# Maximum passes of two heads as a pair on the two row halves of TensorE

### What is the reference?

```
xn = layernorm(x)
q, k, v = xn @ Wq.T, xn @ Wk.T, xn @ Wv.T
q, k = rope(rms_norm(q)), rope(rms_norm(k))
scores = einsum('bhqd,bhkd->bhqk', q, repeat(k, 4))
attn = softmax(scores)
out = einsum('bhqk,bhkd->bhqd', attn, repeat(v, 4))
x = x + out @ Wo.T + ffn(xn)
```

### What does the change do?

Maximum tiles of the main stage are numbered anew: tile `i` belongs to pair `i // 2`, and the two tiles of a pair are the same query tile of two neighbouring heads. A pair is issued in even slots, both tiles one after the other: the even head's on rows 0 to 63 of the array, the odd head's on rows 64 to 127. Each contracts over 64 rows, high part of q by high part of k, where before a tile contracted over 128 rows, (high and low part of q) by high part of k. For this the odd heads hold their high part in rows 64 to 127 of `q_split` and their low part in rows 0 to 63; the even heads are as before. The copy of the high parts becomes one transfer for each head. Group 1, whose maxima lie partly in group 0's slots, has its own list of slots; its first four tiles use the 64-row form on one half. There are 118 pairs in all.

```diff
@@ -47,9 +47,7 @@
            11: ("out_turn", 1), 12: ("turn", 2), 13: ("out", 0), 14: ("ffn2", 0)}
 
 ROW_1_SLOT = 5
-MAX_DONE_0 = 13
-MAX_TWICE_1 = (5, 6, 7)
-MAX_HI = 3
+PAIRS_1 = {0: (1, 6), 1: (1, 7), 2: (2, 0), 4: (2, 1), 5: (2, 2), 7: (2, 3), 8: (2, 4), 10: (2, 5), 12: (2, 6), 14: (2, 7)}
 
 
 
@@ -58,8 +56,8 @@
            8: [("turn", 1, 2)], 9: [("xn_turn", 1)], 10: [("lora", 0)], 11: [("lora", 1)], 13: [("turn", 2, 0)],
            14: [("turn", 2, 1), ("maxrow", 1, 0)], 15: [("turn", 2, 2)]}
 GROUP_0_MAX = {0: [(0, 6), (0, 7)], 2: [(0, 8), (0, 9)], 3: [(0, 10), (0, 11)], 4: [(0, 12), (0, 13)],
-               5: [(0, 14), (0, 15)], 8: [(1, 0), (1, 1)], 9: [(1, 2)], 10: [(1, 3)], 11: [(1, 4), (1, 5)],
-               12: [(1, 6), (1, 7)], 13: [(1, 8)], 14: [(1, 9), (1, 10)], 15: [(1, 11), (1, 12)]}
+               5: [(0, 14), (0, 15)], 8: [(1, 0)], 9: [(1, 1), (1, 2)], 10: [(1, 3)]}
+GROUP_0_PAIRS = {11: (1, 2), 12: (1, 3), 14: (1, 4), 15: (1, 5)}
 
 
 def block_of(b, g):
@@ -89,16 +87,20 @@
     return [use for use in uses if not absent.get(use[0]) and not (last and g == 3 and use == ("maxrow", 0))]
 
 
-def max_tiles(b, g, s):
+def max_pair_at(b, g, s):
 
     n = b * GROUPS + g
     if n == 1:
-        twice = sum(t < s for t in MAX_TWICE_1)
-        first = n * SLOTS + MAX_DONE_0 + s + twice
-        tiles = [first, first + 1] if s in MAX_TWICE_1 else [first]
-    else:
-        tiles = [(n + 1) * SLOTS + s]
-    return [(i // SLOTS, i % SLOTS) for i in tiles if i < B * GROUPS * SLOTS]
+        return PAIRS_1.get(s)
+    return (n + 1, s // 2) if s % 2 == 0 and n + 1 < B * GROUPS else None
+
+
+def max_tile_of(m, i):
+
+    if m == 0:
+        return i // NT, i % NT
+    pair = i // 2
+    return 2 * (pair // NT) + i % 2, pair % NT
 
 
 class Use:
@@ -363,9 +365,11 @@
 
                 sp.wait_ge(hi_ready, HI_0[pair] if m == 0 else m * 6 + 2 * pair + 4)
                 if m:
-                    sp.wait_ge(hi_copied[pair], 16 * m)
-                sp.dma_start(q_split[m % GROUPS][0:64, 2 * pair:2 * pair + 2, :].bitcast(F32),
-                             q_hi[m % GROUPS][0:64, 2 * pair:2 * pair + 2, :].bitcast(F32)).then_inc(hi_copied[pair], 16)
+                    sp.wait_ge(hi_copied[pair], 32 * m)
+                for odd in range(2):
+                    head, rows = 2 * pair + odd, slice(64 * odd, 64 * odd + 64)
+                    sp.dma_start(q_split[m % GROUPS][rows, head, :].bitcast(F32),
+                                 q_hi[m % GROUPS][0:64, head, :].bitcast(F32)).then_inc(hi_copied[pair], 16)
 
             copy_hi(0, 0)
             copy_hi(0, 1)
@@ -696,25 +700,25 @@
                 lo = NQK - P if j == 0 else (j - 1) * P
                 turn4(u, lambda t: rotated[parity][:, t, lo:lo + P])
 
-            def max_tile(m, s):
-
+            def max_pair(m, p):
 
                 slot = m % GROUPS
-                if s % 8 == (MAX_HI if m == 1 and s < 8 else 0):
-                    pe.wait_ge(hi_copied[s // 8], m * 16 + 16)
-                    if m == 1:
-                        for j in ((0, 1), (2,))[s // 8]:
-                            read(pe, early["turn", 1, j])
-                wait(pe, max_done, m * SLOTS + s - 1)
-                nc.tensor.matmul(max_ps[s % 2][:], q_split[slot][:, s // NT, (s % NT) * P:(s % NT + 1) * P],
-                                 k_hi[slot][:], start=True, stop=True).then_inc(max_full, 1)
-
-            def max_tile_hi(m, s, rounded):
-
-                head, rows = s // NT, slice((s % NT) * P, (s % NT + 1) * P)
+                if p % NT == 0 or (m == 1 and p == 2):
+                    pe.wait_ge(hi_copied[p // NT], 32 * (m + 1))
+                pe.wait_ge(max_done, m * SLOTS + 2 * p)
+                for odd in range(2):
+                    head, c = max_tile_of(m, 2 * p + odd)
+                    half_array = slice(64 * odd, 64 * odd + 64)
+                    nc.tensor.matmul(max_ps[odd][:], q_split[slot][half_array, head, c * P:(c + 1) * P],
+                                     k_hi[slot][half_array, :], start=True, stop=True).then_inc(max_full, 1)
+
+            def max_tile_hi(m, i, rounded):
+
+                head, c = max_tile_of(m, i)
+                rows = slice(c * P, (c + 1) * P)
                 pe.wait_ge(hi_ready, 6 * m + rounded)
-                wait(pe, max_done, m * SLOTS + s - 1)
-                nc.tensor.matmul(max_ps[s % 2][:], q_hi[m][0:64, head, rows], k_hi[m][0:64, :], start=True,
+                wait(pe, max_done, m * SLOTS + i - 1)
+                nc.tensor.matmul(max_ps[i % 2][:], q_hi[m][0:64, head, rows], k_hi[m][0:64, :], start=True,
                                  stop=True).then_inc(max_full, 1)
 
             def first_max_tile(s):
@@ -742,12 +746,12 @@
                 elif c == 0 and hd % 2 == 0:
                     pe.wait_ge(max_placed, n * 32 + 32 + 8 * hd)
                 if n == 0 and s == 0:
-                    pe.wait_ge(hi_copied[0], 16)
+                    pe.wait_ge(hi_copied[0], 32)
                     pe.wait_ge(hi_ready, 4)
                     read(pe, early["turn", 0, 1])
                     read(pe, early["turn", 0, 0])
                 if n == 0 and s == 8:
-                    pe.wait_ge(hi_copied[1], 16)
+                    pe.wait_ge(hi_copied[1], 32)
                     pe.wait_ge(early_turn_read, 1)
                 wait(pe, exp_done, n * SLOTS + s - 1)
                 keys = slice(c * P, (c + 1) * P)
@@ -850,10 +854,10 @@
                 for m, tile in GROUP_0_MAX.get(s, []):
                     if m == 0:
                         first_max_tile(tile)
-                    elif tile < MAX_HI:
-                        max_tile_hi(1, tile, 3)
                     else:
-                        max_tile(m, tile)
+                        max_tile_hi(1, tile, 3 + tile % 2)
+                if s in GROUP_0_PAIRS:
+                    max_pair(*GROUP_0_PAIRS[s])
                 if s == 1:
                     first_max_row(1)
                 if s >= NT:
@@ -905,8 +909,9 @@
                     score_tile(n, g, s)
                     for what, arg, u in uses_at(b, g, s):
                         scratch_work(b, g, what, arg, u)
-                    for m, tile in max_tiles(b, g, s):
-                        max_tile(m, tile)
+                    at = max_pair_at(b, g, s)
+                    if at:
+                        max_pair(*at)
                     hd = s // NT - 1
                     if hd >= 0:
                         pv_tile(n * HG + hd, g, hd, s % NT)
@@ -965,14 +970,16 @@
                 else:
                     for k in range(2):
                         head = 2 * j - 2 + k
-                        last = nc.vector.tensor_tensor(q_split[slot][64:128, head, :], ps[64 * k:64 * k + 64, :],
+                        last = nc.vector.tensor_tensor(q_split[slot][64 - 64 * k:128 - 64 * k, head, :],
+                                                       ps[64 * k:64 * k + 64, :],
                                                        q_hi[slot][0:64, head, :].bitcast(F32), ALU.subtract)
                 last.then_inc(scratch_free[u.bank], 1)
 
-            def reduce_max(m, s):
-                slot = m % GROUPS
-                dve.wait_ge(max_full, m * SLOTS + s + 1)
-                nc.vector.tensor_reduce(neg_max[slot][:, s:s + 1], max_ps[s % 2][:], AX.X, ALU.max,
+            def reduce_max(m, i):
+                head, c = max_tile_of(m, i)
+                column = head * NT + c
+                dve.wait_ge(max_full, m * SLOTS + i + 1)
+                nc.vector.tensor_reduce(neg_max[m % GROUPS][:, column:column + 1], max_ps[i % 2][:], AX.X, ALU.max,
                                         negate=True).then_inc(max_done, 1)
 
             def normalise(head, hd, parity):
@@ -1090,7 +1097,8 @@
             reduce_max(0, 7)
             dve.wait_ge(hi_ready, 6)
             for k in range(2):
-                last = nc.vector.tensor_tensor(q_split[0][64:128, 2 + k, :], pv_ps[1][64 * k:64 * k + 64, :],
+                last = nc.vector.tensor_tensor(q_split[0][64 - 64 * k:128 - 64 * k, 2 + k, :],
+                                               pv_ps[1][64 * k:64 * k + 64, :],
                                                q_hi[0][0:64, 2 + k, :].bitcast(F32), ALU.subtract)
             last.then_inc(early_turn_read, 1)
             scale_weights(0)
@@ -1107,6 +1115,10 @@
                     normalise(s // NT - 2, s // NT - 2, 0)
                 for m, tile in GROUP_0_MAX.get(s, []):
                     reduce_max(m, tile)
+                if s in GROUP_0_PAIRS:
+                    m, pair = GROUP_0_PAIRS[s]
+                    reduce_max(m, 2 * pair)
+                    reduce_max(m, 2 * pair + 1)
                 for use in GROUP_0.get(s, []):
                     if use[0] == "turn":
                         split(early[use], use[1], use[1], use[2])
@@ -1166,8 +1178,10 @@
                     if s % NT == 0:
                         hd = s // NT - 2
```

(6 more changed lines are left out.)

### Where does the old version spend its time?

How to read it: one execution, slowest core, us unless ns; L and a number is a source line. 1 busy time by engine, 2 the same in 40 slices (tenths; PEclk the granted TensorE clock), 3 DMA queues, 4 the chain that set the end, 5 groups by cost and what they waited for, 6 DMA issues and landing times.

```text
span 571.9 us, 9719 instructions
## 1 busy us (share of the span) xinstructions
PE 550.5 (96%) x3690; PEld 487.2 (85%) x3690; DVE 386.0 (67%) x778; ACT 319.3 (56%) x623; POOL 283.6 (50%) x171
## 2 busy tenths in 40 slices
PE   3899899999999999999999999999999999999995
PEld 2567799898989989898899989899899989889894
DVE  6996799667767676767666587676657777665322
ACT  4657467565565746556554645757454664736341
POOL 4797928648184563817457381845638283000000
PEclk9989999999999999999999999999999999999998
DMA  7111110000010000100001000100001000100000
GB/s 207 23 52 37 56 38 2 20 19 20 20 38 20 0 20 20 38 20 20 19 1 38 20 20 19 38 20 1 20 19 39 19 20 20 18 21 1 20 1 18
DMA packets 11151, 15.25 MB, mean 27 GB/s; under 512 B 1409, under 2 KB 8353, under 8 KB 11105
## 3 DMA queue, kind: packets, MB, share of 16 engines
q1 hardware_dynamic: 11104, 14.63, 11.1%
HBM read 5.05 MB, written 1.05 MB: 11 GB/s over the span
## 4 chain that ended last, share of the span: by engine, by line
PE 92%; DVE 4%; ACT 1%; DMA 1%; issue 1%; SPq 0%; DVEq 0%
PE pv_ps L768 37%; PE score_ps L754 13%; PE score_ps L755 10%; PE max_ps L709 10%; PE scratch_ps L682 7%; PE scratch_ps L885 2%; PE scratch_ps L896 2%; PE scratch_ps L688 2%; PE scratch_ps L690 2%; PE scratch_ps L689 2%; PE scratch_ps L789 1%; PE scratch_ps L791 1%; PE scratch_ps L790 1%; DMA xn_t<-w_proj 1%; PE max_ps L717 1%; DVE neg_max L975 1%
## 5 line engine op out<-in xcount | busy, mean ns | idle before, releaser
L768 PEld LDWEIGHTS pv_ps<-v_one,probs 128*128 128x128 f32 x2048 | 267.3, 191 | 17.1 <-issue 4.2
L546 ACT ACTIVATE probs<-score_ps 128x512 f32<-128x512 f32 x256 | 152.7, 596 | 220.8 <-PE score_ps L755 220.4
L975 DVE TENSOR_REDUCE neg_max<-max_ps 128x1 f32<-128x512 f32 x256 | 174.3, 687 | 128.8 <-PE max_ps L709 124.1
L768 PE MATMUL pv_ps<-v_one,probs 128*128 128x65 f32 x2048 | 256.1, 268 | 0.0
L754 PE MATMUL score_ps<-q_split,k_hi 128*128 128x512 f32 x256 | 122.5, 478 | 0.0
L709 PE MATMUL max_ps<-k_hi,q_split 128*128 128x512 f32 x237 | 107.6, 459 | 0.0
L755 PE MATMUL score_ps<-q_hi,k_lo 65*128 65x512 f32 x256 | 101.4, 396 | 0.0
L453 POOL TENSOR_TENSOR rotated<-raw 128x1280 f32<-128x1280 f32 x12 | 27.9, 2322 | 99.1 <-ACT v_one L512 99.1
L461 POOL TENSOR_TENSOR rms_rs<-sum_eps,minus_half 128x20 f32<-128x20 f32 x15 | 53.1, 3543 | 1.2
L709 PEld LDWEIGHTS max_ps<-k_hi,q_split 128*128 128x128 f32 x237 | 44.5, 189 | 9.0 <-issue 3.1
L968 DVE TENSOR_TENSOR q_split<-scratch_ps,q_hi 64x512 fp32r<-64x512 f32 x62 | 42.8, 690 | 11.1 <-ACT q_hi L526 10.5
(11 more groups left out here) (117 smaller groups left out, 648.6 us busy)
## 6 DMA issues: line engine op xcount, KB each, us to landing
q_split<-q_hi SPq DMA_DIRECT2D x32, 256.0 KB, 3.0
out_tok<-x SPq DMA_DIRECT2D x5, 256.0 KB, 3.3
out<-out_tok SPq DMA_DIRECT2D x4, 256.0 KB, 3.8
xn_t<-w_proj SPq DMA_DIRECT2D x1, 576.0 KB, 6.9
h<-x SPq DMA_DIRECT2D x2, 256.0 KB, 3.5
o_tok<-wo SPq DMA_DIRECT2D x1, 512.0 KB, 3.5
q_hi<-max_row SPq DMA_DIRECT2D x31, 4.0 KB
o_tok<-qweights SPq DMA_DIRECT2D x1, 384.0 KB, 5.2
```

Source lines behind the costliest of these rows:

```text
L546: nc.scalar.activation(probs[s // NT % 2][:, s % NT, :], score_ps[s % 2][:], ACT.Exp).then_inc(exp_done, 1)
L768: last = nc.tensor.matmul(pv_ps[hd % 2][:, c * 65:(c + 1) * 65], probs[hd % 2][:, kc, c * P:(c + 1) * P], v_one[slot][:, kc, :], start=(kc ...
L975: nc.vector.tensor_reduce(neg_max[slot][:, s:s + 1], max_ps[s % 2][:], AX.X, ALU.max, negate=True).then_inc(max_done, 1)
```

### How long did it take before?

| | before |
|---|---|
| time, median of 3 (lowest to highest) | 574.16 us (573.96 to 581.22) |
| the profiled execution's own time | 573.66 us |
| its span | 571.9 us |
| TensorE matmul busy | 550.5 us, 96%, 3690 records |
| TensorE weight load busy | 487.2 us, 85% |
| VectorE busy | 386.0 us, 67% |
| ScalarE busy | 319.3 us, 56% |
| GpSimd busy | 283.6 us, 50% |
| share of TensorE on the chain that ended last | 92% |

### Faster or slower?

Change in run time: +3.8%.

The changed kernel takes 602.68 us, median of four runs (597.88 to 628.0), beside 574.22 us for the kernel before. The ratio is 1.0383, 95% interval 1.0249 to 1.0516: slower. It leaves out the two runs of the changed kernel above 600 us, whose mean granted TensorE clock was lower (0.972 and 0.936, against 0.991 in the other two). The profiled execution took 597.88 us, with a span of 596.1 us against 571.9.

The account below looks back on a forecast made before the run. The prediction took TensorE, busy 96% of the span, to bound the kernel. Each pair would cost about 0.69 us against 0.47, so 0.22 us times 118, about 26 us, gave 600 us, range 585 to 616.

Parts of the forecast that it names:

- TensorE sets the time: Where the change acts, TensorE is busy 96% of the span, so its gain or loss goes almost wholly into the end.
- The surcharge: At each 64-row pass: leaving and re-entering the full array costs 0.29 us, plus about 0.1 us estimated at the entry.
- Two overlapping streams: In each pair: 0.23 us for one stream, 0.05 to 0.1 for the second start and load; about 0.69 us with surcharge.
- 0.22 forecast: Loss forecast for each of 118 pairs: about 0.69 us for a pair, against 0.47 us for two full-array passes.
- VectorE's two reductions: In even slots VectorE gets both reductions; its 1.4 us fits in two slots of about 1.6 us, so nothing added.
- The smaller copies to the row halves: Copies to the row halves were claimed not to sit on the path; no time was added for them.
- Full clock: TensorE was taken to have full clock through the main stage; no clock loss was added.
- total of about 26 us: Whole loss forecast over the main stage's pairs: 0.22 us times 118, giving 600 us.
- rival forecast of 547 us: Switching costs nothing with both halves in use: 118 passes of 0.23 us fall away, about 27 us; faster by over 2%: 0.09.

### Why was the prediction right?

A group's work is cut into 16 slots of about 2 us, and the pairs stand in even slots. The main cause of the loss is the price of switching TensorE from the whole array to a half and back, about 0.39 us each time; the overlap of a pair's two passes gives back 0.23 of it, so 0.167 us is lost for each of 118 pairs, 19.7 of the 24.2 us. The price was told apart by one row: with each single maximum pass of the kernel before on 64 rows, every slot grew by 0.38 to 0.40 us; with the same pass on 65 rows, no slot grew by more than 0.01, and the run at nearly full clock took 572.49 us against 571.49 to 579.17 for the kernel before. With both passes of a pair put back to all 128 rows, and all else as changed, a group of 16 slots took 34.23 us, against 35.62 changed and 34.01 before; the whole took 577.14 us in its run at the highest mean clock (0.994), against 597.88 (0.991) for the changed kernel.

- **TensorE sets the time, so a gain or loss on it goes into the end: right.** Its busy time grew by 24.8 us and the span by 24.2 us; the matmuls' records stayed the same in number.
- **The surcharge belongs to leaving and re-entering the full array, 0.29 us behind the pass and about 0.1 at its entry: right in cause and sum, by luck in the split.** The trace after shows the weight loader idle for 0.17 us before a pair and 0.25 us behind it, with nothing in the profile that it waits for, where before the next weights were loaded while the pass streamed. Between 65 and 64 rows, with the same work ahead, the entry grew by 0.18 us, the start-to-start time of the pass by 0.10 and of the product behind it by 0.10: 0.38 together, but 0.20 and not 0.29 from the pass on. The forecast had set a 64-row pass behind transposes (1.34 us to the next score pass) against a full pass right behind a score pass (1.05); behind transposes the full pass takes 1.12. What that put 0.09 too high was put 0.08 too low at the entry. The Trainium skill, in "TensorEngine Tiling (Array Packing)", Key Properties, says that changing the tiling mode drains TensorE; by that rule each pair would lose time at both its edges, and the trace agrees, with those two idle gaps. The price measured here was 0.39 us.
- **Two overlapping streams cost one stream and 0.05 to 0.1 us for the second: the size was too high.** From a pair to the next score pass is 1.35 us, from a single 64-row pass 1.34. With both passes on the same half, the slots of pairs grew by 0.22 to 0.23 us, but for slot 12. So overlap is whole, to 0.01 us. It saves 0.23 us a pair against 0.39 us for the switch: 0.395 us more in an even slot, 0.228 less in an odd one, 0.167 us lost for each pair instead of the 0.22 forecast, and 118 x 0.167 = 19.7 us instead of 26. The Trainium skill, in "TensorEngine Tiling (Array Packing)", Theoretical Speedup, gives a speedup of up to 2 for a dimension of at most 64. Here that holds for the streams alone: two passes took 0.47 us on the full array, and the pair 0.23 us and the switch.
- **VectorE's two reductions fit in two slots, so nothing was added: wrong by 3.0 us.** The reductions do fit, but in slot 10 they stand, with a sum of squares, ahead of the step that frees a scratch bank, and slot 12's transposes wait for that bank about 0.27 us in eleven groups. With that step moved ahead, slot 12 fell from 2.71 to 2.43 us.
- **The smaller copies to the row halves aren't on the path: right.** Their number doubled to 64, each half as large, and no wait of TensorE in the trace after is put down to one of them.
- **Full clock: right for the main stage, not at the start.** From 185 to 555 us the granted clock was 1.00 of the upper level, 2.4 GHz. From 70 to 78 us it was 0.57, 3.4 us lost; in the kernel before it was 0.66 from 28 to 33 us, 1.7 us lost. The sum forecast held no such term.

So the total of about 26 us came out near the measured 24.2 of span because errors offset, which was luck: 6.3 us too much for the pairs, about 4.7 us left out for the bank and the clock. The rival forecast of 547 us, a switch that costs nothing when both halves are in use, was refuted by the price in every even slot.

### What carries over to other kernels?

Two matmuls of 64 rows on the two row halves do run side by side, but between matmuls of the whole array the pair pays about 0.39 us for the switch, more than the 0.23 us that one saved stream of 512 columns is worth. Gather half-array passes into one visit (two on the same half, one behind the other, cost 0.22 us more than one; more than two were not tried), or keep them above 64 rows where they stand alone (65 and 128 rows cost the same here). Look for passes of 64 rows that the kernel has already: the time from the start of the work ahead of such a pass to the start of the second instruction behind it, beside the same for a full pass with the same work ahead, shows the price before anything is built.

### What was not expected of the hardware?

One row more is faster: 64 rows cost 0.38 us more than 65 in the same place. A stretch at half clock, near the start of the main stage, came in runs of very different length: 70 to 78 us in the changed kernel's profile, 57 to 136 us with 65 rows, where TensorE was busy for all 79 us of it and three of four runs were near 607 us while one took 572.49. Just ahead of the fall at 57 us TensorE had done feed-forward preparation on 32 rows; in the kernel before the same work ended without a fall. What sets it off, or ends it, stays open; here such stretches were larger than most differences between kernels, so slots were compared behind them, where the clock was 1.00.
